# A guided-attention and expert kernel: layer-norm roots by Newton steps on VectorE instead of powers on POOL, squares placed behind the exponential, last influence and trajectory placed first

## What was changed

- The two roots of the layer norm's variances leave POOL. VectorE works them out in ten small operations a window: a first guess by integer arithmetic on the bits and three Newton steps of three operations each, put one by one between its larger operations.
- The guard of the step lengths' squares moves from POOL (a maximum) to ScalarE (an addition of 1e-36), and ScalarE drains once per unit instead of four times.
- ScalarE's sums of the weights' squares come behind the exponential of their window, and partly in other windows: those of W1 in windows 0 and 1 instead of 1 and 2, that of the bias in window 2 instead of 3.
- In window 8 VectorE does the influence of the last unit first, and TensorE the last trajectory ahead of that window's transposes and logits.
- The product of the sums stands ahead of the influence of unit 4, in another bank. The numbers of idle products change. One low split of W2 moves from the last windows behind the table.

```diff
...
-        sums_ps = bank[7][:, 320:336]
+        sums_ps = bank[2][:, 320:336]
         rank_ps = bank[7][:, 340:340 + NT * E]
...
@@ -336,16 +340,7 @@
                 pool.wait_ge(s["sumsq"], u + 1)
                 if u >= 2:
                     pool.wait_ge(s["mags"], u - 1)
-                if u >= 1:
-                    pool.wait_ge(s["rmag"], u)
-                pool.tensor_scalar(guarded[:, :], sumsq_in[u % 2][:, :], 1e-36, None, ALU.max).then_inc(s["guarded"], 1)
-                pool.wait_ge(s["guarded"], u + 1)
-                pool.tensor_tensor(rmag[u % 2][:, :], guarded[:, :], half[:, 0:NT], ALU.pow).then_inc(s["rmag"], 1)
-
-            def std_roots(u):
-
-                pool.wait_ge(s["vars"], u + 1)
-                pool.tensor_tensor(rstd[u % 2][:, :, :], vars_[u % 2][:, :, :], half[:, :].rearrange("p (a k) -> p a k", a=2), ALU.pow).then_inc(s["rstd"], 1)
+                pool.tensor_tensor(rmag[u % 2][:, :], guarded[:, :], half[:, :], ALU.pow).then_inc(s["rmag"], 1)
...
                     tokens()
-                if 2 <= i <= NU + 1:
-                    std_roots(i - 2)
                 if i == 5:
...
@@ -421,6 +414,10 @@
                 pe.wait_ge(s["ET"], u + 1)
                 if u >= 1:
                     pe.wait_ge(s["V"], u)
+                if u == 4:
+                    pe.wait_ge(s["sums"], 6)
+                    pe.wait_ge(s["gains"], 1)
+                    pe.matmul(sums_ps, ones[:, :], sums[:, :], start=True, stop=True).then_inc(s["sums_ps"], 1)
                 for k in range(NT):
                     m = pe.matmul(tile_of(infl_ps, k), ET[u % 2][:, k * P:(k + 1) * P], gdz[:, :], start=True, stop=True)
...
-                if u == 1:
-                    pe.wait_ge(s["sums_read"], 1)
...
             for i in range(0, NU + 4):
                 if i == NU:
                     pe.wait_ge(s["nT_sb"], NU)
-                if NU <= i < NU + 3:
-                    spin(nT_ps[:, :], 3)
                 if i < NU:
                     nT_(i)
                 if i >= 4:
                     rank(i - 4)
+                if i == NU:
+                    traj(NU - 1)
                 if 3 <= i <= NU + 2:
                     xT_(i - 3)
                 if i < NU:
                     sims(i)
                 elif i < NU + 3:
-                    spin(nT_ps[:, :], 3)
+                    spin(nT_ps[:, :], 2)
                 if 3 <= i <= NU + 2:
                     logits(i - 3)
-                if 1 <= i <= NU:
+                if 1 <= i < NU:
                     traj(i - 1)
                 if i < NU:
                     infl(i)
-                if i == 4:
-
-                    pe.wait_ge(s["sums"], 6)
-                    pe.wait_ge(s["gains"], 1)
-                    pe.wait_ge(s["shifted"], 2)
-                    pe.matmul(sums_ps, ones[:, :], sums[:, :], start=True, stop=True).then_inc(s["sums_ps"], 1)
+                elif i < NU + 2:
+                    spin(nT_ps[:, :], 4)
             pe.wait_ge(s["counted"], NU)
             pe.matmul(log_ps[:, 300:300 + E], ones16[:, :], carry16[:, :], start=True, stop=True).then_inc(s["tot_ps"], 1)
-            spin(nT_ps[:, :], 16)
+            spin(nT_ps[:, :], 12)
             pe.wait_ge(s["table"], 1)
-            spin(nT_ps[:, :], 18)
+            spin(nT_ps[:, :], 14)
             pe.wait_ge(s["split_lo"], 1)
-            spin(nT_ps[:, :], 10)
+            spin(nT_ps[:, :], 6)
...
@@ -589,9 +580,11 @@
             def sumsq(u):
                 act.wait_ge(s["diff"], u + 1)
                 for k in range(NT):
-                    a = act.activation(sq[:, :], Dd[u % 3][:, k // 2, k % 2, :], ACT.Square, accum_out=sumsq_in[u % 2][:, k:k + 1])
-                    act.drain()
-                act.nop().then_inc(s["sumsq"], 1)
+                    act.activation(sq[:, k, :], Dd[u % 3][:, k // 2, k % 2, :], ACT.Square, accum_out=sumsq_in[u % 2][:, k:k + 1])
+                act.drain()
+                if u >= 1:
+                    act.wait_ge(s["rmag"], u)
+                act.activation(guarded[:, :], sumsq_in[u % 2][:, :], ACT.Identity, bias=tiny[:, 0:1]).then_inc(s["sumsq"], 1)
...
-                if 1 <= i < 3:
-                    squares(W1, 2 * i - 2)
-                    squares(W1, 2 * i - 1)
-                if 3 <= i < 5:
-                    if i == 3:
-                        squares_bias()
-                    squares(W2, 2 * i - 6)
-                    squares(W2, 2 * i - 5)
                 if i == 0:
                     tanh(1)
                 if 0 <= i < NU:
                     et(i)
+                if 0 < i < 2:
+                    squares(W1, 2)
+                    squares(W1, 3)
+                if i == 2:
+                    squares_bias()
+                if 3 <= i < 5:
+                    squares(W2, 2 * i - 6)
+                    squares(W2, 2 * i - 5)
+                if 0 <= i < NU:
                     np_(i)
+                if i == 0:
+                    squares(W1, 0)
+                    squares(W1, 1)
                 if i != 0 and i + 1 < NU:
                     tanh(i + 1)
                 if i == NU + 2:
@@ -781,6 +778,40 @@
...
+                def root(*range_):
+
+                    x = vars_[y % 2][:, :, :]
+                    for n in range(*range_):
+                        if n == 0:
+                            dve.wait_ge(s["vars"], y + 1)
+                            ts(guess[:, :, :].bitcast(I32), x.bitcast(I32), -0.5, float(ROOT_MAGIC), ALU.mult, ALU.add).then_inc(s["rooting"], 1)
+                        else:
+                            dve.wait_ge(s["rooting"], 10 * y + n)
+                            if n % 3 == 1:
+                                a = tt(square[:, :, :], guess[:, :, :], guess[:, :, :], ALU.mult)
+                            elif n % 3 == 2:
+                                a = stt(square[:, :, :], square[:, :, :], -0.5, x, ALU.mult, ALU.mult)
+                            else:
+                                a = stt(guess[:, :, :] if n < 9 else rstd[y % 2][:, :, :], square[:, :, :], 1.5, guess[:, :, :], ALU.add, ALU.mult)
+                            a.then_inc(s["rooting"], 1)
...
-                if i == 5:
-                    scales(0)
+                if i == NU:
+                    weight_sums()
+                    influences()
                 if do_y:
                     dve.wait_ge(s["traj_ps"], y + 1)
                     for h in range(2):
                         a = ts(sy[:, WI, 2 * h:2 * h + 2].unsqueeze(2), pair(traj_ps[h])[:, :, D:D + 1], EPS_WSUM, None, ALU.max)
                     a.then_inc(s["wsum"], 1)
-                if do_v:
-                    dve.wait_ge(s["infl_ps"], v + 1)
-                    for h in range(2):
-                        a = dve.reciprocal(sv[:, ZI, 2 * h:2 * h + 2].unsqueeze(2), pair(infl_ps[h])[:, :, D:D + 1])
-                    a.then_inc(s["zi"], 1)
+                if do_v and i < NU:
+                    weight_sums()
+                if i == 5:
+                    scales(0)
...
                     dve.reciprocal(sy[:, SS, :], sy[:, WI, :]).then_inc(s["ss"], 1)
-                if do_v:
-                    dve.wait_ge(s["zi"], v + 1)
-                    tt(sv[:, Q, :], sv[:, ZI, :], sv[:, MT, :], ALU.mult).then_inc(s["q"], 1)
+                if do_v and i < NU:
+                    quotients()
...
-                if do_v:
+                if do_v and i < NU:
...
                     scales(10)
-                if do_v:
+                if do_v and i < NU:
                     influence(1)
...
-                if do_v:
+                if do_v and i < NU:
                     influence(2)
+                if do_y:
+                    root(0, 1)
+                if do_v and i < NU:
                     influence(3)
+                if do_y:
+                    root(1, 2)
                 if do_r:
                     dve.wait_ge(s["logits_ps"], r + 1)
                     if r == 0:
...
                     tt(lg[:, :, :], log_ps[:, 0:NT * E].rearrange("p (k e) -> p k e", k=NT), by_expert(brb[:, :]), ALU.add).then_inc(s["lgs"], 1)
+                if do_y:
+                    root(2, 3)
                 if do_d:
                     diff(i + 2, 0)
                     if i < 1:
                         diff(i + 2, 1)
+                if do_y:
+                    root(3, 4)
                 if i == -2:
                     guide()
...
                 if do_f:
                     direction(2)
+                if do_y:
+                    root(8, 9)
+                if do_f:
                     direction(3)
+                if do_y:
+                    root(9, 10)
                 if do_r:
                     dve.wait_ge(s["equal"], r + 1)
                     dve.tensor_copy(oh16[:, :, :], oh[:, :, :]).then_inc(s["onehot"], 1)
                 if do_y:
-                    dve.wait_ge(s["rstd"], y + 1)
+                    dve.wait_ge(s["rooting"], 10 * y + 10)
```

(13 more changed lines are left out.)

## The program it belongs to

```python
def attention(x, guide):                       # x 16x256x128, guide 64x128
    diffs = x[:, 1:, :] - x[:, :-1, :]
    windows = diffs[:, clip(pos - W + k), :]        # the last W=8 steps of each position
    mag = norm(windows); normed = windows / mag     # 0 where mag <= 1e-6
    combined = pos_weights * tanh(2 * mag)
    sims = normed @ guide.T / (norm(normed) * norm(guide))
    influence = softmax(2 * sims) @ guide
    blended = 0.6 * normed + 0.4 * influence
    return (blended * combined).sum(2) / max(combined.sum(2), 1e-8)

def ffn(x, Wr, br, ln_g, ln_b, W1, b1, W2, b2):     # 8 experts, 128 -> 512 -> 128
    probs = softmax(x @ Wr + br); gate, e = max(probs), argmax(probs)
    xn = layernorm(x) * ln_g + ln_b
    h = relu(xn @ W1[e] + b1[e])
    return (h @ W2[e] + b2[e]) * gate

x = layernorm(x + attention(x, guide))
x = layernorm(x + ffn(x, ...))                      # eps 1e-5 in both
```

## Where the time went without the edit

| | before |
|---|---|
| median of 3 runs | 210.64 us (209.96 to 214.26) |
| profiled execution, its own time | 209.3 us |
| its span in the trace | 207.5 us |
| granted clock of TensorE, mean | 0.92 |
| busy: TensorE, VectorE, ScalarE, POOL | 158.8, 156.7, 150.6, 119.4 us |
| first block's row loads issued | from 114.48 us |

### One profiled run, no edit

The page is one execution under the profiler, slowest core; times in us unless marked ns, Lnnn a source line. Parts: engine busy times, 40 slices in busy tenths (PEclk is TensorE's granted clock), DMA queues, the critical chain, the costliest instruction groups (busy, mean ns, idle before and its releaser), DMA issues.

```text
span 207.5 us, 5576 instructions
## 1 busy us (share of the span) xinstructions
PE 158.8 (77%) x1489; PEld 123.2 (59%) x1489; DVE 156.7 (76%) x780; ACT 150.6 (73%) x444; POOL 119.4 (58%) x207
## 2 busy tenths in 40 slices
PE   0068979697796995985389788998998998999500
PEld 0024846566484683943324378997997897998300
DVE  2445197595999868489689169999999999899910
ACT  2458888989877595628302499999999999998520
POOL 4424140608698784848772311777787677777660
PEclk9999999979999999597559999999999999999955
DMA  6998590000101011000132311222222222211000
GB/s 158 313 379 245 146 283 16 0 0 3 52 5 52 28 42 39 26 28 26 52 113 73 76 29 45 68 56 74 79 63 73 67 63 77 68 52 30 27 11 0
DMA packets 16416, 15.75 MB, mean 76 GB/s; under 512 B 2810, under 2 KB 13142, under 8 KB 16386
## 3 DMA queue, kind: packets, MB, share of 16 engines
q1 hardware_dynamic: 13458, 10.83, 18.8%
q0 software_dynamic: 2272, 4.27, 6.2%
q10 hardware_dynamic: 656, 0.30, 0.5%
HBM read 10.52 MB, written 5.33 MB: 76 GB/s over the span
## 4 chain that ended last, share of the span: by engine, by line
issue 42%; DVE 20%; SPq 16%; ACT 12%; DMA 4%; PE 3%; POOLq 1%; POOL 0%; ACTq 0%; DVEq 0%
DVE hl L1068 8%; DVE z L1077 3%; ACT hh L726 3%; SPq L281 3%; DMA XR<-rows 3%; DVE zpart L1073 3%; DVE bn L1081 3%; ACT OUT L735 3%; SPq L264 2%; ACT xt L717 2%; ACT xs L712 2%; SPq L266 2%; SPq L270 2%; SPq L262 1%; ACT sd L731 1%
## 5 line engine op out<-in xcount | busy, mean ns | idle before, releaser
L402 POOL DMA_INDIRECT out<-OUT,tok x39 | 40.5, 1039 | 24.7 <-issue 23.8
L367 POOL DMA_INDIRECT rows<-R,place x32 | 32.8, 1025 | 9.2 <-issue 8.6
L573 PE MATMUL bank<-W2hl,hh 128*128 x156 | 32.5, 273 | 4.6 <-issue 2.7
L559 PE MATMUL bank<-sel,bias 96*128 96x128 bf16 x156 | 34.4, 220 | 0.0
L561 PE MATMUL bank<-xh,W1h 128*128 128x128 f16 x156 | 34.0, 218 | 0.0
L563 PE MATMUL bank<-xh,W1l 128*128 128x128 f16 x156 | 34.0, 218 | 0.0
L562 PE MATMUL bank<-xl,W1h 128*128 128x128 f16 x156 | 33.9, 217 | 0.0
L414 PE MATMUL bank<-ones 128*128 128x512 bf16 x95 | 30.6, 433 | 3.0 <-ACT xT L632 2.2
L1068 DVE SCALAR_TENSOR_TENSOR hl<-bank,hh 128x512 f16<-128x512 f32 x39 | 26.9, 691 | 2.8 <-ACT hh L726 2.0
L576 PE MATMUL bank<-W2hl,hl 128*128 x156 | 27.9, 219 | 0.0
L726 ACT ACTIVATE hh<-bank 128x512 f16<-128x512 f32 x39 | 23.2, 595 | 2.6 <-issue 1.1
(11 more groups left out here) (169 smaller groups left out, 476.6 us busy)
## 6 DMA issues: line engine op xcount, KB each, us to landing
XR<-rows SPq DMA_DIRECT2D x39, 66.0 KB, 1.8
W<-in_ffn_W SPq DMA_DIRECT2D x1, 2048.0 KB, 11.2
X<-in_attn_embeddings SPq DMA_DIRECT2D x2, 512.0 KB, 8.9
X<-in_attn_embeddings SPq DMA_DIRECT2D x1, 768.0 KB
out<-OUT,tok POOLq DMA_INDIRECT x39
XN<-in_attn_embeddings SPq DMA_DIRECT2D x2, 256.0 KB, 8.2
rows<-R,place POOLq DMA_INDIRECT x32
C<-in_constants SPq DMA_DIRECT2D x1, 428.0 KB, 4.4
```

The costliest lines, as they stand in the source:

```text
L367: pool.indirect_dma_start(out=rows[:, :], out_offset=bass.IndirectOffsetOnAxis(ap=place[u][:, k:k + 1], axis=0), in_=R[u][:, k, :], in_off ...
L402: pool.indirect_dma_start(out=out[:, :], out_offset=bass.IndirectOffsetOnAxis(ap=tok[k][:, 0:1], axis=0), in_=OUT[k][:, :], in_offset=None ...
L559: pe.matmul(h, bias3[:, c * P:(c + 1) * P], sel, start=True, stop=False)
L573: pe.matmul(y[:, 0:2 * D], hh[k][:, c * P:(c + 1) * P], w, start=c == 0, stop=False)
```

## Expected

VectorE was taken to bound the eight windows from about 50 us, up to 116 us. Terms +1.5 +0.5 -1.5 -1.1 -0.8 gave -1.4 us; leaning a little further, likeliest 208.8 us, range 205.0 to 212.2.

## Timing with the edit

Slower: a run takes 5.4% more time than it did.

The kernel became slower: 220.56 us median (218.5 to 222.3, 10 runs) against 210.31 us for the kernel before (207.21 to 214.26, 10 runs). The ratio is 1.0536, with a 95% interval of 1.0462 to 1.0609. The prediction was 208.8 us, with a range of 205.0 to 212.2. By the ratio the loss is about 11 us.

What follows compares the result with a forecast made beforehand.

Steps and rivals of the forecast that it cites:

- the early trajectory: Window 8: last trajectory ahead of the logits makes its products ready several microseconds sooner, gaining 1.1 of VectorE's 1.71 us wait.
- the Newton steps: Ten added VectorE operations per window: 1.5 us in windows 5 and 6, 0.5 us in the last three, forecast 2.0 us.
- the price of the queue: Window 8: logits queue behind the last trajectory on TensorE; put at 0.6 us, leaving 1.1 of 1.71 us as gain.
- only windows 5 and 6 would pay in full: Where VectorE is full, ten small operations cost about 0.8 us a window, 1.5 us in all for these two.
- the early windows: First three windows: waits for tanh and root absorb most of 2.4 us; 1.5 us less in all, Newton steps included.
- The fewer idle products at the stage's end: After the splits, six spins instead of ten, whose weight loads took 1.84 us, give 0.8 us less.
- this split: One large split leaves the path to the expert table but must still end before the blocks: counts nothing.
- The way to the other side: Strongest slower case: Newton steps cost 0.8 us in all eight windows, logits' delay eats the early trajectory; near 214 us.

## Review

### Why the prediction was wrong

The forecast was 1.4 us less by its sum and 208.8 us as the likeliest time; measured were 10 us more, 220.56 against 210.31 us (11 us by the ratio). Two parts of the change make the loss: the early trajectory, about 5 us, and the Newton steps, about 7 us. The others together come to nothing that the runs can show.

**The last trajectory, put ahead of the logits on TensorE, is a loss of about 5 us instead of a gain of 1.1.** The prediction held that with influence and trajectory first the trajectory's sums would be ready several microseconds sooner, and that the logits, queued behind it, would leave 1.1 us of a 1.71 us wait as gain. That the sums are ready sooner held: counted from VectorE's reciprocal of unit 7, they were there 7.1 us later instead of 10.8. The step that failed is the price of the queue, put at 0.6 us. The trajectory of unit 7 needs VectorE's last influence (ready at 86.84 us) and writes the banks from which VectorE, in that very window, still reads the trajectory of unit 6 (until 88.52 us); the kernel says so in its wait on `y`, which the diff doesn't touch. So TensorE, free from 84.6 us on, stood 3.97 us, and then ran the products for 3.81 us at the low clock. The transposes of unit 5 had their rows at 84.62 us and started at 92.17 us, since the trajectory stood ahead of them; before the change they started 0.8 us after VectorE's reciprocal of unit 7, after it 6.9 us. VectorE waited 4.65 us for their logits and read them 10.1 us after that reciprocal instead of 6.6. With this one order put back on TensorE the kernel took 215.31 us instead of 220.56, and that wait was gone. How much of the 5 us is the shared banks and how much the influence that wasn't ready was not tested; of the 3.97 us that TensorE stood, 1.7 us lie behind the moment when its inputs were ready. The Trainium skill, in "TensorE: Matmul & The Clock Gate", part 2, step by step, says that products stay in program order and only weight loads are pulled ahead; the trace agrees: no transpose passed the waiting trajectory, 7.5 us long.

**The Newton steps, forecast at 2.0 us, cost about 7.** Put alone into the kernel before, they made it 3.3% slower (215.65 us; the interval reaches from 4.3 to 9.6 us). The price of one was right: VectorE is busy 6.4 us longer for 80 operations, 0.08 us each. In the timeline after, a step sits between two other operations like this (start, length):

```profile
60.91 0.15 DVE L946 TENSOR_TENSOR st<-sumsq_in,rmag 128x4 f32<-128x4 f32 x1
60.98 0.15 DVE L808 TENSOR_TENSOR square<-guess 128x8 f32<-128x8 f32 x1
61.06 0.41 DVE L765 TENSOR_TENSOR Dd<-XN,X 128x256 f32<-128x256 f32 x1
```

Wrong was the step that only windows 5 and 6 would pay in full and the early windows hide theirs in waits, and wrong was the silence on TensorE's clock. With the Newton steps alone the granted clock was 0.50 from 45 to 50 us, where it was 1.00 before, and that window took 12.6 us from one unit's influence sums to the next, where it took 9.8 us before. With six idle products a window added the clock was 1.00 there and the window took 9.3 us, as long as with those products and without Newton steps. Ahead of the fall TensorE had waited 2.10 us for the exponential and 1.00 us for the normalised rows. Between the two kernels with idle products the Newton steps cost 2.0 us by the medians and 2.9 us by the ratios, near the 2.0 us that the prediction had. But the clock isn't all of it. With the Newton steps alone the influence sums fell behind the kernel before by 2.8 us from unit 3 to 4 and 1.5 us from unit 4 to 5, with the low clock in both windows (43 to 53 and 60 to 64 us), and by another 2.8 and 1.1 us in the next two windows, at a clock of 1.00. The size alone would also fit that nearly all of VectorE's added 6.4 us is paid. So the fall of the clock likely carries a part; since the kernel with the idle products alone was itself about 3 us slower than before and the clock fell elsewhere all the same, the share isn't settled.

**The early windows, forecast at 1.5 us less, came 1.7 us late.** VectorE reached the influence sums of unit 3 at 43.98 instead of 42.24 us. The two squares that moved into window 0 stand there ahead of ScalarE's own squares and copy for unit 1: with the weights' squares put back, the influence sums of unit 1 came 1.8 us earlier. By unit 7 nothing of it was left (85.19 against 85.24 us), and that kernel's 219.09 us can't be told from 220.56.

**The fewer idle products at the stage's end, forecast at 0.8 us less, gave nothing.** Their weight loads took 0.98 us instead of 1.84, as forecast. But one split had moved behind the table, so that VectorE ended the splits 10.5 us after it began to copy the tokens' totals (115.36 to 125.83) instead of 9.3 (105.19 to 114.45), and TensorE stood 3.00 us before it could begin those products. ScalarE had the first block's rows ready at 126.05 us, and their transposes started at 127.22 us, behind the products. From the tokens' totals to these transposes it was 11.9 us instead of 11.6 (105.19 to 116.82). The prediction had said that this split counts nothing; it took back what the products gave.

The way to the other side that the prediction named, Newton steps dear in all windows and the logits' delay eating the early trajectory, was the right one. Its 214 us was too low mainly because it priced the second as a lost gain, and it was a loss of about 5 us.

### What to carry to other kernels

Before a group of products is put ahead, look for when its inputs come and for what its outputs overwrite: if another engine still makes those inputs or reads those banks in the same window, the products wait for it, and what stands behind them on TensorE waits too, as the transposes here did for 7.5 us with their rows ready. Work that moves onto the fullest engine can cost far more than the issue time that seems exposed, as the Newton steps did here with about 7 us for 2.0: measure the moved part alone, and read the granted clock of each window beside the waits.

### What the runs showed of the hardware

TensorE's granted clock fell to 0.50, the lower of its two levels (1.2 GHz), in another stretch of the middle windows in nearly every kernel of this study: from 41 to 45 us before, 46 to 53 us after, 43 to 53 us with the Newton steps alone, 70 to 73 us with idle products alone. With the Newton steps alone, waits of 2.10 and 1.00 us came ahead of the fall, and the window took 12.6 us; where the clock stayed at 1.00 it took 9.3 us.

Ten small VectorE operations of 128x8 elements and POOL's one power of the same tile (1.67 us) do the same here. The ten take 0.8 us of VectorE's issue time, but on the engine that was full; from the start of the guess to the end of the last step it was 3.4 us between 59 and 64 us (59.79 to 63.16), since other operations stand between them.
